# Two weight splits on GpSimd wait for VectorE, and two mixes move behind the score masks

## The edit

In the list of GpSimd, blocks 3 and 4 get a wait between the inverse root and the weight split: in block 3 until VectorE has made the first norm's shift of the second half, in block 4 until VectorE has normed its batch with the second norm. In VectorE's list, the mix of batch 0 goes from the end of slot 41 to slot 42, behind its masks, and that of batch 1 from the end of slot 42 to slot 43, behind its masks. One top-k step each leaves slots 42 and 43, and one each joins slots 45 and 46.

```diff
 TOPK_OF_SLOT.update({n: 2 if n < 47 or n == 50 else 3 for n in range(36, 57)})
-TOPK_OF_SLOT.update({35: 0, 36: 3, 42: 1, 43: 1, 45: 1, 46: 1})
+TOPK_OF_SLOT.update({35: 0, 36: 3, 42: 0, 43: 0, 45: 2, 46: 2})
...
     (38, "end"): [("shift", 0, 0)],
-    (41, "end"): [("mix", 0)],
+    (42, "early"): [("mix", 0)],
     (42, "mid"): [("symmetric", 2)],
-    (42, "end"): [("mix", 1), ("stats", 1, 0)],
+    (42, "end"): [("stats", 1, 0)],
+    (43, "early"): [("mix", 1)],
     (43, "end"): [("stats", 1, 1), ("moments", 1, 0)],
...
                 if n in (3, 4):
                     run(POOL_AFTER[n])
+
+                    pool.wait_ge(*((shift_done[0], HALVES) if n == 3 else (normed_dve, HALVES)))
                 if n in SPLIT_BLOCK:
                     ffn_lo(SPLIT_BLOCK[n])
```

## The program it belongs to

```python
x = layernorm(x + attention(x))              # 16 heads of 128, causal
A = sigmoid(sim) * (sim >= top-76 threshold of the row)      # sim from ctx_512
x = layernorm(x + (1 - gamma) * x + gamma * (A + A.T) / 2)   # "mix"
x = layernorm(x + moe(x))                    # 32 experts of width 96, top 8, rerouted
```

## Where the time went without the edit

| what | before |
|---|---|
| time, median of 3 runs | 524.33 us (523.59 to 525.03) |
| profiled execution, its own time | 524.01 us |
| its span in the profile | 522.2 us |
| busy: PE | 508.5 us, 97% |
| busy: DVE | 359.6 us, 69% |
| busy: ACT | 308.1 us, 59% |
| busy: POOL | 340.7 us, 65% |
| slots 42 and 43 | about 200 to 210 us of the span |
| FFN blocks 3 to 6, where the second half is normed | about 313 to 335 us |

### Profiler output for the unedited kernel

How to read it: one execution, slowest core, us unless ns; L and a number is a source line. 1 busy time by engine, 2 the same in 40 slices (tenths; PEclk the granted TensorE clock), 3 DMA queues, 4 the chain that set the end, 5 groups by cost and what they waited for, 6 DMA issues and landing times. The chain is left out here.

```text
span 522.2 us, 10379 instructions
## 1 busy us (share of the span) xinstructions
PE 508.5 (97%) x3372; PEld 457.9 (88%) x3372; DVE 359.6 (69%) x1025; ACT 308.1 (59%) x746; POOL 340.7 (65%) x396
## 2 busy tenths in 40 slices
PE   8999999999999999999999999799999999999995
PEld 6899999999999999899988988688888888888894
DVE  2679878889888888888896548765534444444466
ACT  5887778778777776786767554554223333322234
POOL 5866767778667887766769554788826464633224
PEclk9999999999999999999999999999999999999999
DMA  7731121233212221221210152342054333112012
GB/s 204 238 127 52 41 82 52 52 91 102 86 58 63 72 62 35 69 62 50 63 32 11 40 188 78 112 134 84 9 167 129 101 113 120 63 61 62 30 52 83
DMA packets 27382, 43.47 MB, mean 83 GB/s; under 512 B 4160, under 2 KB 11968, under 8 KB 27328
## 3 DMA queue, kind: packets, MB, share of 16 engines
q1 hardware_dynamic: 27328, 42.79, 26.5%
HBM read 41.60 MB, written 1.18 MB: 82 GB/s over the span
## 5 line engine op out<-in xcount | busy, mean ns | idle before, releaser
L729 POOL TENSOR_TENSOR silu_c<-silu_g,cw 128x512 f32<-128x512 f32 (+1 forms) x52 | 63.5, 1221 | 87.0 <-ACT silu_g L924 49.3
L971 DVE TENSOR_TENSOR h_lo<-h_sb,h_hi 128x512 fp32r<-128x512 f32 (+1 forms) x52 | 58.7, 1128 | 72.0 <-ACT h_hi L932 71.9
L595 POOL TENSOR_SCALAR probs_n<-probs,inv_sum,zero 128x128 f32<-128x128 f32 (+1 forms) x128 | 63.8, 508 | 54.3 <-DVE inv_sum L1010 52.8
L804 ACT ACTIVATE probs<-s_neg,row_min 128x128 f32<-128x128 f32 (+1 forms) x128 | 57.0, 447 | 45.9 <-DVE row_min L1004 45.9
L971 DVE TENSOR_TENSOR qk<-bank_f,qk 128x512 fp32r<-128x512 f32 x64 | 44.2, 690 | 13.5 <-ACT qk L773 13.4
L773 ACT ACTIVATE qk<-bank_f 128x512 fp32r<-128x512 f32 x64 | 37.5, 586 | 19.8 <-PE bank_f L1270 19.7
L579 POOL TENSOR_TENSOR wf_lo<-wf_raw,wf_hi 128x768 fp32r<-128x768 f32 x24 | 48.8, 2033 | 0.3 <-ACT wf_hi L826 0.3
L924 ACT ACTIVATE silu_g<-bank_s 128x512 f32<-128x512 f32 (+1 forms) x26 | 14.7, 564 | 52.8 <-PE bank_s L1270 52.7
L924 ACT ACTIVATE silu_g<-bank_f 128x512 f32<-128x512 f32 (+1 forms) x26 | 14.6, 563 | 49.0 <-PE bank_f L1270 49.0
L579 POOL TENSOR_TENSOR v_lo<-v_raw,v_hi 128x512 fp32r<-128x512 f32 x32 | 42.7, 1334 | 1.0 <-ACT v_hi L785 1.0
L932 ACT ACTIVATE h_hi<-h_sb 128x512 fp32r<-128x512 f32 (+1 forms) x52 | 30.8, 593 | 15.5 <-DVE h_sb L1221 15.5
(11 more groups left out here) (239 smaller groups left out, 1877.5 us busy)
## 6 DMA issues: line engine op xcount, KB each, us to landing
wf_raw<-w_ffn SPq DMA_DIRECT2D x24, 384.0 KB, 3.8
cw<-combine_dram SPq DMA_DIRECT2D x29, 192.0 KB, 2.8
raw_b<-w_qk SPq DMA_DIRECT2D x16, 256.0 KB, 2.8
raw_v<-w_v SPq DMA_DIRECT2D x16, 256.0 KB, 2.6
raw_o<-w_o SPq DMA_DIRECT2D x32, 128.0 KB, 2.2
raw_a<-w_qk SPq DMA_DIRECT2D x15, 256.0 KB, 2.6
cw<-combine_dram SPq DMA_DIRECT2D x30, 128.0 KB, 2.8
cw<-combine_dram SPq DMA_DIRECT2D x33, 64.0 KB, 2.7
```

What stands on the lines that cost most here:

```text
L595: pool.tensor_scalar(dst[:, part], probs[:, part], inv_sum[:, j:j + 1], zero[:, 0:1], ALU.mult, ALU.add).then_inc(norm_done, 1)
L729: pool.tensor_tensor(silu_c[n % 2][:, part], silu_g[n % 2][:, part], cw[n % CW_BUFS][:, part], ALU.mult).then_inc(silu_c_done, 1)
L804: act.activation(probs[:, part], s_neg[:, part], ACT.Exp, bias=row_min[:, j:j + 1], scale=-1.0, accum_out=row_sum[:, j:j + 1]).then_inc(ex ...
L971: return dve.tensor_tensor(dst, src, hi.bitcast(F32), ALU.subtract)
```

## A guess before measuring

The prediction took TensorE to bound the kernel, its matmuls queued nearly all the time where the change acts. Its terms summed to 524.3 − 2.5 (FFN) − 0.5 (slots) = 521.3 us, with a range of 520.3 to 523.6.

## Timing with the edit

Change in run time: -0.85%.

| what | before | after |
|---|---|---|
| time, median | 524.47 us (523.59 to 525.03, 4 runs) | 520.30 us (519.89 to 520.73, 4 runs) |
| ratio to before, 95% interval | | 0.9915 (0.9901 to 0.9928) |
| profiled execution, its own time | 524.01 us | 519.89 us |
| its span | 522.2 us | 518.1 us |
| busy: PE | 508.5 us, 97% | 507.3 us, 98% |

The change is 4.2 us faster by the medians and 4.5 us by the ratio (3.8 to 5.2), which is an estimate of its own and not the quotient of the two medians. The forecast was 3.0 us; the median after lies at the lower edge of the range.

A forecast was written before the change was run, and what follows sets the result against it.

The forecast's parts named there:

- The shifts: FFN, VectorE: both shifts, held by GpSimd's weight splits for 1.79 and 1.75 us, shrink to about 0.2 us, saving 3.15 in all.
- what is taken from these two waits should come off the time: TensorE's waits, 2.8 us for the second batch pair's normalised tokens and 0.5 us in slot 43: savings there shorten the time.
- The FFN's term: Second batch pair's normalised tokens: 3.15 us won at the shifts less 0.6 at the first mix, so some 2.5 us earlier.
- The slots' term: Slots 42 and 43: masks and exponents come about a microsecond earlier, covering TensorE's 0.5 us wait for a VectorE residual.
- The way to end slower: Slots: mixes behind masks, held 1.7 us each, delay inverse sums; new TensorE waits, 526.3 us; slower by over 0.3%: 0.05.

## Looking back

### Why the prediction was right about the shifts and too small in its sum

The forecast was 521.3 us, 3.0 us less than before; 520.30 us were measured, 4.2 us less by the medians and 4.5 by the ratio. By traces and runs the parts are 1.2 us (the attention slots) + 2.1 (the FFN, net) + 1.1 (the clock) = 4.4 us, where the forecast had 0.5 + 2.5 + nothing.

**The shifts: right.** The forecast said that VectorE's two tiny shifts (128x4) are held by GpSimd's weight splits and would shrink from about 1.8 to 0.2 us once the split stands behind them. They take 0.16 us. With the two waits alone the kernel took 521.48 us against 524.67. This is the main cause of the measured gain: 3.2 of about 4.5 us, 2.1 of it in TensorE's matmuls coming earlier and 1.1 in its clock (below); the slots' rearrangement has the rest. The Trainium skill, "SBUF — State Buffer", section "Who interferes with whom", says that VectorE and GpSimd share a pair of ports as an exclusive lock, that a VectorE instruction with two SBUF inputs contends there with a GpSimd instruction that reads SBUF, and that the order of issue decides which of them blocks. The traces agree: before, the split ran from 318.77 to 320.60 us and the shift, which started second, from 318.83 to 320.62; VectorE's statistics, with one input, took 1.39 us without a split beside them (before) and 1.40 beside one (in the kernel that makes block 4's split ahead of the inverse root).

**The step that failed: "what is taken from these two waits should come off the time".** More came off than was taken: the forecast put the clock behind the wait at nothing. Behind the 2.8 us wait TensorE's granted clock can fall to its lower level: it was 0.50 for 3 us in the trace of the kernel with only the slots changed, with matmuls every 0.43 us instead of 0.23. By the mean clocks this happened in most executions of the kernel before (0.991 to 0.996 in 27 of 29 runs, 0.998 in two); after the change the mean was 0.996 to 0.998 in all four. The profile from which the forecast was made was of an execution in which it did not fall, so its rows could not show the price. With five matmuls that nobody needs put into the wait, and nothing else changed, the kernel before took 523.62 us instead of 524.73: 1.1 us, with the wait's end where it was. That matches the 1.1 us by which the two waits alone gained more (3.2) than TensorE's lead in their trace (2.1).

**The FFN's term: 2.5 forecast, 2.1 net.** The forecast was 3.15 us won at the two shifts less 0.6 that the first mix loses to the split, now beside it. From the first shift's start to the transposes the chain took 12.4 us before and 9.4 after, 3.0 us less. The first mix did lose some 0.5 us, but the second had waited 0.24 us for ScalarE before and no longer does, so that the two together took 1.97 us instead of 1.74: 0.2 us lost and not 0.6. The rows of before:

```profile
321.78 0.75 DVE L1071 SCALAR_TENSOR_TENSOR xs<-xs,gam,adj 128x512 f32<-128x512 f32 x1 [1.16 <-ACT xs L831]
322.77 0.75 DVE L1071 SCALAR_TENSOR_TENSOR xs<-xs,gam,adj 128x512 f32<-128x512 f32 x1 [0.24 <-ACT xs L831]
...
331.20 0.63 PE L1338 MATMUL bank_a<-ident,xs 128*128 128x128 f32 x4 [2.82 <-DVE xs L1076]
```

TensorE gained 3.3 us up to block 4: all of the 2.8 us wait, and gaps of 0.2 and 0.3 us ahead of two down projections. Then 1.2 us went back. In block 4 GpSimd waits 1.05 us for the norm, its split then delays the gated product of block 5 by 1.0 us, and from there its list has no gap until the router, whose `onehot` TensorE now waits for (0.6 us). GpSimd's timeline after the change shows it running without a pause from 326.08 us on:

```profile
327.88 1.73 POOL L730 TENSOR_TENSOR silu_c<-silu_g,cw 128x512 f32<-128x512 f32 x1
329.58 1.84 POOL L580 TENSOR_TENSOR wf_lo<-wf_raw,wf_hi 128x768 fp32r<-128x768 f32 x1
331.39 1.71 POOL L730 TENSOR_TENSOR silu_c<-silu_g,cw 128x512 f32<-128x512 f32 x1
333.06 1.85 POOL L580 TENSOR_TENSOR wf_lo<-wf_raw,wf_hi 128x768 fp32r<-128x768 f32 x1
334.87 1.74 POOL L730 TENSOR_TENSOR silu_c<-silu_g,cw 128x512 f32<-128x512 f32 x1
336.57 1.84 POOL L580 TENSOR_TENSOR wf_lo<-wf_raw,wf_hi 128x768 fp32r<-128x768 f32 x1
```

With that split put ahead of the inverse root, in time that GpSimd had free, nothing was given back in the trace, and the kernel took 519.28 us, 1.0 us less than with the whole change. The forecast followed the chain to TensorE's next wait and stopped there.

**The slots' term: 0.5 forecast, 1.2 measured.** The forecast took the one wait listed for slot 44's value projection. But the mix, held by a GpSimd split (1.73 us), had put slot 43's masks 1.6 us late: they came at 207.14 us before and at 204.72 after, of which 0.85 us are the start of the execution. TensorE met that twice: 0.7 us at the value projection, and 0.5 us from there to the output projection right behind it, where a gap of 0.35 us does not stand in the list of waits. The rows of before:

```profile
207.14 0.27 DVE L1000 TENSOR_TENSOR s_hl<-bank_s,mask 128x128 f32<-128x128 f32 x1
...
209.01 0.17 DVE L1010 RECIPROCAL inv_sum<-row_sum 128x2 f32<-128x2 f32 x1 [0.71 <-ACT probs L804]
...
210.24 0.39 PE L1268 MATMUL bank_f<-wv_hi,xt_hi 128*128 128x256 f32 x1 [0.53 <-DVE qk L971]
```

With the slots alone the kernel took 523.41 us instead of 524.67, 1.26 us less. The mix itself did not get faster (1.78 us, held by GpSimd's attention split); it moved to where ScalarE's exponents cover it.

**The way to end slower** was that mixes behind the masks delay the inverse sums. The mix of batch 1 did so by 0.6 us: ScalarE's exponents ended at 206.56 us, and the inverse sum of slot 43 came at 207.16. But that is still earlier than before, 209.01 (0.85 us of this from the start of the execution), and no new wait opened there.

About 0.85 us of the lead in the trace after lie ahead of slot 0 and belong to that execution, not to the change.

### What to carry to other kernels

A tiny VectorE operation on the critical path that starts just after a long GpSimd one, and ends with it, is a sign that it is held; here moving the long one behind it cost a wait in GpSimd's list and won 1.6 us each time. Put the long one where its own engine is idle anyway (ahead of the step that waits), or its delay comes back as the next wait, here 1 us of it. When a gap of TensorE of some microseconds closes, look at the granted clock behind the gap in several executions: the gap's price can be longer than the gap.

### What the runs showed of the hardware

- A TensorE wait of 2.8 us was followed by 3 us at a granted clock of 0.50 in one trace and by none in another with the same wait; by the mean clocks (0.991 to 0.996 in 27 of 29 runs of the kernel before, 0.996 to 0.999 in the runs of kernels whose wait is 1.2 us or less) it falls in most executions. A wait of 1.2 us left the mean at 0.996 to 0.999 in all five runs. The Trainium skill, "TensorE: Matmul & The Clock Gate", Part 1, gives the clock gate a half level (1.2 GHz) and a full one (2.4 GHz); the stretches at 0.50 and 1.00 agree.
- Keeping TensorE busy with work that nobody needs (2.32 us of matmuls inside the wait) made the kernel 1.1 us faster.
- The start of an execution differs by up to 0.9 us between executions in when the first projection's matmuls reach their full rate; a comparison of two traces should be made by leads at the same matmul, so that this is seen and left out.
